# Layer 1's attention with its splits and sums on VectorE instead of GpSimd, and the clip mask made as bytes by VectorE from six load buffers

### What does this kernel compute?

```python
# layer 0: scaled dot-product attention, 4 heads of 64
scores = clip(q @ k.T / 8, -10, 10)
scores = where(adj == 0, -10, scores)
x = layernorm(x + layernorm(softmax(scores) @ v @ Wo.T + bo + x) * gamma + beta)
# layer 1: graph attention, 4 heads of 64
q = (x @ W).reshape(N, 4, 64)
e = leaky_relu(e_src[:, None] + e_dst[None, :], 0.2)     # per head
attn = softmax(where(adj > 0, e, NEG_INF))
out = layernorm(x + elu(attn @ q))
```

### Which lines change?

In the projection VectorE writes edge bits straight into the bytes of the clip mask, for every four pieces turns them with one word operation (`turn_to_clip`), and ScalarE has no part in the mask; the adjacency has six load buffers instead of four. In layer 1 GpSimd keeps only the last step of the norm. The products, casts, subtractions and sums run on VectorE: for head 0 in four pieces ahead of the units that use them, for the next heads within units 5 to 7 of the pass before. VectorE makes one sign row, the first; ScalarE makes all others. The exponential of the ELU moves from unit 4 to 6, its addition from 6 to 7.

```diff
-    A_RING, L_RING = 4, 4
+    A_RING = 6
+
+    MASK_PIECES = 4
...
-            def take_mask(n):
...
                                          ).then_inc(high_ready, 1)
-                    if slot >= 1:
-                        for n in range(first_piece[slot - 1], first_piece[slot]):
-                            take_mask(n)
...
-                if n >= L_RING:
-                    dve.wait_ge(mask_ready, n - L_RING + 1)
-                nc.vector.tensor_scalar(lowered[n % L_RING][:], adj_in[n % A_RING][:], 0.0, -2 * RAW_CLIP, ALU.is_equal,
-                                        ALU.mult).then_inc(lowered_ready, 1)
+                nc.vector.tensor_scalar(l0.clip_mask[:, r * PIECE:(r + 1) * PIECE, g * QG:(g + 1) * QG],
+                                        adj_in[n % A_RING][:], 0.0, EDGE_BITS, ALU.not_equal, ALU.mult
+                                        ).then_inc(nonzero_ready, 1)
...
+
+            def turn_to_clip(n):
+
+                g, r = pieces[n]
+                rows = slice((r + 1 - MASK_PIECES) * PIECE, (r + 1) * PIECE)
+                words = l0.clip_mask[:, rows, g * QG:(g + 1) * QG].bitcast(I32)
+                dve.wait_ge(nonzero_ready, n + 1)
+                nc.vector.tensor_scalar(words, words, MINUS_CLIP_WORD, None, ALU.bitwise_xor).then_inc(mask_ready, 1)
...
                     for n in range(first_piece[slot], first_piece[slot + 1]):
                         take_edges(n)
+                        if n % MASK_PIECES == MASK_PIECES - 1:
+                            turn_to_clip(n)
...
     LEVELS = NT.bit_length() - 1
 
-    SUM_STEPS = LEVELS + 1
-    PREP_STEPS = 4 + SUM_STEPS
-
-    FIRST_SPLITS = (slice(0, PAIR), slice(PAIR, 2 * PAIR))
-    FIRST_TILES = FIRST_SPLITS[-1].stop
...
+    PIECES = (slice(0, PAIR), slice(PAIR, 2 * PAIR), slice(2 * PAIR, 4 * PAIR), slice(4 * PAIR, NT))
 
     def by_vector(u, j2):
 
         n, q = units[u]
-        shared = q % (2 if passes[n][2] == NT else 4) == 1
-        return (shared or u == 0) and j2 == 1
+        return u == 0 and j2 == 1
...
-            def prepare(h):
...
-            def split_rest():
...
-                prepare(h)
...
-                if n == 0 and q < len(FIRST_SPLITS):
-                    pe.wait_ge(first_split, q + 1)
-                if n == 0 and PAIR * q == FIRST_TILES:
-                    pe.wait_ge(rest_step, 4)
-                if q == (0 if h > 0 else UNITS - 1):
-                    pe.wait_ge(split_ready, h + 1)
+                if n == 0:
+                    for k, tiles in enumerate(PIECES):
+                        if PAIR * q == tiles.start:
+                            pe.wait_ge(low_ready, k + 1)
+                if h > 0 and q == 0:
+                    pe.wait_ge(low_ready, len(PIECES) + h)
+                if q == UNITS - 1:
+                    pe.wait_ge(totals_ready, h + 1)
                 pe.wait_ge(negative_ready, u + 1)
...
+            def take_products(h, tiles, side):
+
                 count = tiles.stop - tiles.start
-                values = l1.v1[:, 0, tiles, 2:VW + 1]
+                factor = l1.factors[:, h, side, tiles].unsqueeze(2).to_broadcast([P, count, DV])
+                if side == 0 and h > 0:
+                    dve.wait_ge(low_ready, len(PIECES) + h - 1)
+                nc.vector.tensor_tensor(product[:, side, tiles], l1.v1[:, h, tiles, 2:VW + 1], factor, ALU.mult
+                                        ).then_inc(product_ready, 1)
...
+            def take_low(h, tiles):
+                i = h % 2
+                if h >= 2:
+                    dve.wait_ge(matrices_used, UNITS * (h - 1))
+                nc.vector.tensor_tensor(low[i][:, :, tiles], product[:, :, tiles], high[i][:, :, tiles], ALU.subtract
+                                        ).then_inc(low_ready, 1)
+
+            def split_piece(k):
+
+                tiles = PIECES[k]
                 for side in range(2):
-                    factor = l1.factors[:, 0, side, tiles].unsqueeze(2).to_broadcast([P, count, DV])
-                    nc.vector.tensor_tensor(product[:, side, tiles], values, factor, ALU.mult).then_inc(first_step, 1)
-                dve.wait_ge(first_step, 3 * n + 2)
-                nc.vector.tensor_copy(high[0][:, :, tiles], product[:, :, tiles]).then_inc(first_step, 1)
-                dve.wait_ge(first_step, 3 * n + 3)
-                nc.vector.tensor_tensor(low[0][:, :, tiles], product[:, :, tiles], high[0][:, :, tiles], ALU.subtract
-                                        ).then_inc(first_split, 1)
+                    take_products(0, tiles, side)
+                dve.wait_ge(product_ready, 2 * (k + 1))
+                nc.vector.tensor_copy(high[0][:, :, tiles], product[:, :, tiles]).then_inc(high_cast, 1)
+                dve.wait_ge(high_cast, k + 1)
+                take_low(0, tiles)
+
+            def cast_high(h):
+
+                i = h % 2
+                if h >= 2:
+                    dve.wait_ge(matrices_used, UNITS * (h - 1))
+                dve.wait_ge(product_ready, 2 * (len(PIECES) + h))
+                nc.vector.tensor_copy(high[i][:], product[:]).then_inc(high_cast, 1)
+
+            def split_head(h):
+                dve.wait_ge(high_cast, len(PIECES) + h)
+                take_low(h, slice(0, NT))
+
+            def sum_tiles(h):
+
+                values = l1.v1[:, h, :, 2:VW + 1]
+                if h > 0:
+                    dve.wait_ge(totals_ready, h)
+                for level in range(LEVELS):
+                    width = TH >> level
+                    pairs = ((values[:, 0:width, :], values[:, width:2 * width, :]) if level == 0 else
+                             (tile_sums[:, 0:width, :], tile_sums[:, width:2 * width, :]))
+                    if level > 0:
+                        dve.wait_ge(summed, LEVELS * h + level)
+                    nc.vector.tensor_tensor(tile_sums[:, 0:width, :], *pairs, ALU.add).then_inc(summed, 1)
+
+            def cast_totals(h):
+                i = h % 2
+                if h >= 2:
+                    dve.wait_ge(bank_summed, first_bank[h - 1])
+                dve.wait_ge(summed, LEVELS * (h + 1))
+                nc.vector.tensor_copy(total_high[i][:], tile_sums[:, 0, :]).then_inc(totals_cast, 1)
+
+            def split_totals(h):
+                i = h % 2
+                dve.wait_ge(totals_cast, h + 1)
+                nc.vector.tensor_tensor(total_low[i][:], tile_sums[:, 0, :], total_high[i][:], ALU.subtract
+                                        ).then_inc(totals_ready, 1)
 
             def take_sign(u, j2):
...
-            FINISH = {1: add_sides, 2: invert, 3: divide, 4: add_positive, EXP_AT + 2: add_exponential}
+            FINISH = {1: add_sides, 2: invert, 3: divide, 4: add_positive, UNITS - 1: add_exponential}
...
-            split_first(0)
+            split_piece(0)
             for u, (n, q) in enumerate(units):
                 if u == 0:
                     take_matrices(u)
-                    split_first(1)
+                    split_piece(1)
+                if u == 2:
+                    split_piece(2)
+                if u == 3:
+                    split_piece(3)
+                if u == UNITS - 3:
+                    sum_tiles(0)
+                    cast_totals(0)
+                    split_totals(0)
                 if u + 1 < len(units):
                     for j2 in range(PAIR):
...
                 if n >= 1 and q in FINISH:
                     FINISH[q](n - 1)
+                if n + 1 < H:
+                    if q == SPLIT_AT:
+                        take_products(n + 1, slice(0, NT), 0)
+                        take_products(n + 1, slice(0, NT), 1)
+                    if q == SPLIT_AT + 1:
+                        cast_high(n + 1)
+                        sum_tiles(n + 1)
+                        cast_totals(n + 1)
+                    if q == SPLIT_AT + 2:
+                        split_totals(n + 1)
+                        split_head(n + 1)
...
-EXP_AT = 4
+EXP_AT = 6
+SPLIT_AT = 5
```

More of the change, by code:

```diff
@@ L39 @@
 ONE_IN_F8 = 56.0
+EDGE_BITS = -32.0
+MINUS_CLIP_WORD = 0xB0B0B0B0 - (1 << 32)
 FACTORS = 4
@@ L163, in project_layer0 @@
         bv = sb("bv", [P, F], F32)
-        upper = sb("upper", [P, 1], F32)
+        table_in = sb("table_in", [P, 1], F32)
         table_first = sb("table_first", [P, 1], F32)
@@ L169, in project_layer0 @@
         adj_in = [sb(f"adj_in{i}", [P, PIECE, QG], I32) for i in range(A_RING)]
-        lowered = [sb(f"lowered{i}", [P, PIECE, QG], BF16) for i in range(L_RING)]
         qk_ps = [ps(f"qk_ps{i}", [P, STEP], F32) for i in range(QK_BANKS)]
@@ L196, in project_layer0 @@
         no_edge_ready = sem("no_edge_ready")
-        lowered_ready = sem("lowered_ready")
+        nonzero_ready = sem("nonzero_ready")
         mask_ready = sem("mask_ready")
@@ L285, in keep_whole @@
                 nc.gpsimd.tensor_copy(l0.whole[:, n - 1:n + 1, :, 0:DH], v_sum[n % 2][:]).then_inc(v_whole, 1)
-            nc.gpsimd.memset(upper[:], RAW_CLIP)
```

(33 more changed lines are left out.)

### What does the profiler show before the change?

The page is one execution under the profiler, slowest core; times in us unless marked ns, Lnnn a source line. Parts: engine busy times, 40 slices in busy tenths (PEclk is TensorE's granted clock), DMA queues, the critical chain, the costliest instruction groups (busy, mean ns, idle before and its releaser), DMA issues. The chain is left out here.

```text
span 579.5 us, 18801 instructions; the slowest of 8 cores (567.9 to 579.5 us)
## 1 busy us (share of the span) xinstructions
PE 486.2 (84%) x8129; PEld 379.4 (65%) x8129; DVE 493.2 (85%) x817; ACT 403.7 (70%) x776; POOL 373.2 (64%) x279
## 2 busy tenths in 40 slices
PE   5969765999999999999899897685588699599990
PEld 2535331577777777777577775575478589589990
DVE  1687686899999999999699789829999998997995
ACT  2575575899999999999699623639744087092954
POOL 1464262899999999999699676503996931920012
PEclk9998997999999999999899899887798799799995
DMA  8988992000000000005100000001002002000004
GB/s 202 289 196 254 259 229 86 2 2 3 2 3 2 2 3 2 3 3 168 49 3 2 2 1 1 1 1 76 2 3 75 2 3 77 2 3 5 4 5 145
DMA packets 19313, 31.44 MB, mean 54 GB/s; under 512 B 3296, under 2 KB 9120, under 8 KB 18848
## 3 DMA queue, kind: packets, MB, share of 16 engines
q1 hardware_dynamic: 18208, 28.15, 17.1%
q0 software_dynamic: 1024, 2.10, 1.3%
HBM read 26.02 MB, written 2.13 MB: 49 GB/s over the span
## 5 line engine op out<-in xcount | busy, mean ns | idle before, releaser
L644 POOL TENSOR_TENSOR attend_rest<-attend_probs 128x1024 f16<-128x1024 f32 (+1 forms) x128 | 211.1, 1681 | 17.0 <-ACT attend_probs L568 16.9
L593 DVE SCALAR_TENSOR_TENSOR attend_probs<-attend_s_ps,layer_clip_mask 128x1024 f32<-128x1024 f32 x128 | 156.6, 1225 | 16.6 <-PE attend_s_ps L527 16.6
L1266 PE MATMUL attend_acc<-attend_high,attend_positive 128*128 128x65 bf16 x1024 | 138.9, 198 | 33.2 <-DVE attend_negative L1368 33.1
L568 ACT ACTIVATE attend_probs<-attend_probs 128x1024 f32<-128x1024 f32 x128 | 143.6, 1121 | 10.9 <-DVE attend_probs L593 10.7
L527 PE MATMUL attend_s_ps<-staging_memory,layer_k_parts 128*128 128x512 f16 x512 | 134.0, 386 | 7.5 <-PEq L155 6.8
L1266 PE MATMUL attend_acc<-attend_low,attend_positive 128*128 128x65 f16 x1024 | 138.8, 199 | 0.0
L1266 PE MATMUL attend_acc<-attend_high,attend_negative 128*128 128x65 bf16 x1024 | 138.6, 198 | 0.0
L1266 PE MATMUL attend_acc<-attend_low,attend_negative 128*128 128x65 f16 x1024 | 138.5, 199 | 0.0
L1266 PEld LDWEIGHTS attend_acc<-attend_high,attend_positive 128*128 128x128 fp8e4 x1024 | 103.6, 101 | 35.0 <-DVE attend_negative L1368 22.1
L577 ACT ACTIVATE attend_o_ps<-attend_o_ps,attend_inverse 128x64 f32<-128x64 f32 x448 | 105.2, 347 | 2.4 <-DVE attend_inverse L600 2.4
L1266 PEld LDWEIGHTS attend_acc<-attend_low,attend_negative 128*128 128x128 fp8e4 x1024 | 103.1, 101 | 0.0
(11 more groups left out here) (136 smaller groups left out, 939.1 us busy)
## 6 DMA issues: line engine op xcount, KB each, us to landing
project_adj_in<-adjT SPq DMA_DIRECT2D x32, 512.0 KB, 8.0
project_xT_in<-xT SPq DMA_DIRECT2D x4, 512.0 KB, 8.7
layer_k_parts<-project_k_split POOLq DMA_DIRECT2D x32, 64.0 KB, 6.7
staging_memory<-in_x SPq DMA_DIRECT2D x4, 512.0 KB, 13.0
attend_src_row<-src_rows SPq DMA_DIRECT2D x2, 1024.0 KB, 5.6
out<-staging_memory SPq DMA_DIRECT2D x4, 512.0 KB, 3.2
layer_src_row<-src_rows SPq DMA_DIRECT2D x1, 1024.0 KB, 4.6
project_wkT<-in_Wk SPq DMA_DIRECT2D x1, 256.0 KB, 3.4
```

The lines of the kernel that those rows point to most:

```text
L568: nc.scalar.activation(probs[u % P_RING][:], probs[u % P_RING][:], ACT.Exp, bias=EXP_BIAS, scale=SCALE).then_inc(probs_ready, 1)
L593: nc.vector.scalar_tensor_tensor(out=probs[u % P_RING][:], in0=s_ps[u % S_RING][:], scalar=-RAW_CLIP, in1=l0.clip_mask[:, KT * j:KT * (j + ...
L644: nc.gpsimd.tensor_tensor(rest[u % P_RING][:, :, start:], words[:, :, start:], halves[:, :, 2 * start + 1::2], ALU.subtract).then_inc(rest ...
L1266: mm = nc.tensor.matmul(to[:, side * DV:(side + 1) * DV], sides[side][:, j2, cols], part[:, side, PAIR * q + j2, :], start=start, stop=Fal ...
```

### What were the times without the change?

| what | before |
|---|---|
| time, median of 3 runs | 579.9 us (576.35 to 595.34) |
| profiled execution, its own time | 581.42 us |
| its span, slowest of 8 cores (567.9 to 579.5) | 579.5 us |
| PE busy | 486.2 us (84%) |
| DVE busy | 493.2 us (85%) |
| ACT busy | 403.7 us (70%) |
| POOL busy | 373.2 us (64%) |
| span 415:425, PE / DVE / POOL busy, PE clock | 10.00 / 10.00 / 9.70 us, 0.87 |
| span 455:465, the same | 8.06 / 10.00 / 9.76 us, 0.66 |
| span 475:485, the same | 10.00 / 10.00 / 0.00 us, 1.00 |
| SyncE waited for `const_edge_bytes` before adjacency loads | 63.5 us |

### Did it help?

Change in run time: -6.8%.

The kernel after takes 541.1 us (median of 4, from 536.44), the kernel before 579.07 us on the same chip: a ratio of 0.9317, with a 95% interval of 0.927 to 0.9363, about 39 us less. In some executions the cores of one die show a lower clock and the time is longer; the ratios leave those out. The profiled execution took 536.44 us, its span is 534.7 us (core 0; the cores lie between 525.4 and 534.7).

A forecast was written before the change was run, and what follows sets the result against it. The prediction took layer 1's full passes to be bound by VectorE, and VectorE by GpSimd. Savings of 23 us in layer 1 and 4 us in the projection took 579.9 us to 553 us, range 539 to 566.

The forecast's parts named there:

- two terms too small: The forecast's two savings: 23 us in layer 1's attention passes and 4 us in the projection.
- VectorE bounds the full passes, through GpSimd: Layer 1's full passes: VectorE sets their time, held up by GpSimd; a 1.22 us matrix takes 5.15 us beside GpSimd's float32 work.
- VectorE comes out ahead although it takes on the splits and sums: Layer 1's full passes: VectorE loses stretching and all sign rows but one, gains splits (8 us) and sums; 35.5 us against 42.3.
- ScalarE makes all sign rows just under VectorE's pace, and TensorE's clock does not stay low: Layer 1's full passes: 16 sign rows of 1.99 us take ScalarE 32 us, plus a 1 us exponential, just under VectorE's 35.5.
- the forecast's rival: Layer 1's full passes: ScalarE and VectorE alternate, TensorE's clock stays at half; about 577 us in all; within 2%: chance 0.07.
- A full pass of 35.5 us, so 7 us saved in passes 2 and 3, 9 in pass 1, 23 us for layer 1: Layer 1: 16 matrices of 1.22 us, 8 us of split, some 8 us of sums, division and additions; half passes unchanged.
- 4 us in the projection, because bandwidth may allow little: Projection: earlier loads cut VectorE's 31.3 us adjacency wait, eight word operations of about 1.2 us come on top; 4 us saved.
- The way to end not faster, with ScalarE and VectorE alternating: Layer 1's full passes: sign rows and VectorE's chain do not overlap, passes stay at 42 us, the time at about 577 us.

### Why was the prediction right, and two terms too small?

The forecast was 553 us and the time 541.1: 39 us gained instead of 27, with the mechanism as forecast and two terms of the sum too small.

The main cause is that GpSimd's arithmetic and VectorE's matrix operations took turns instead of running side by side, in passes that VectorE paced; about 30 of the 39 us come from layer 1's attention, where the change ended that and took the sign rows off VectorE, and about 10 from the projection. Added to the changed kernel as work that nobody uses, GpSimd's old arithmetic lengthened layer 1's attention from 156.9 to 197.0 us and brought the time from 541.1 back to 577.9 us. In the kernel before, 23 `positive` and 23 `negative` matrices averaged 2.154 and 1.708 us against 1.22 undisturbed, 33 us of stretching in the stretch from 400 us on; sign rows and divisions add some 7 us. The groups of the kernel before, 400 to 580 us:

```profile
L1363 DVE TENSOR_TENSOR attend_positive<-attend_sign,const_edge_bytes 128x1024 int32<-128x1024 int32 x23 | 49.5, 2154 | 0.1
L1368 DVE TENSOR_TENSOR attend_negative<-attend_positive,const_edge_bytes 128x1024 int32<-128x1024 int32 x23 | 39.3, 1708 | 0.0
```

- *VectorE bounds the full passes, through GpSimd.* Right. In the kernel before, each of the 34 matrices, sign rows and divisions of layer 1 that took more than 1.3 us ended 1.08 or 1.09 us after a GpSimd operation had ended, whatever its own start. The matrices and divisions read two inputs from SBUF, the on-chip memory of the engines; sign rows, which read one tensor, were held too (up to 2.95 us instead of 1.28). This bears out the Trainium skill, "SBUF — State Buffer", section "SBUF: two separate sides": the pair of ports that VectorE and GpSimd share is an exclusive lock, held for a whole instruction by whichever starts first, which concerns VectorE operations with two SBUF inputs or in a mode that uses two ports. In which mode a sign row runs no trace here shows.
- *VectorE comes out ahead although it takes on the splits and sums.* Right. It lost some 40 us of stretching and 18 us of sign rows (12 of 1.28, 4 of 0.75) and gained about 30 us of splits and sums, of which a head costs 8: by these -28 us, and its busy time in the stage did fall from 172.0 to 143.7. Quieting GpSimd alone is not the whole gain. Layer 1 took 187.7 us before and 156.9 after; with GpSimd quiet but the sign rows left with VectorE it took 175.3, and with the rows moved but GpSimd still at work 178.4 (568.3 us in all). So neither half of the change gives half of the 31 us by itself, and the moved rows are worth 9 us beside a working GpSimd and 18 beside a quiet one. Beside the working GpSimd VectorE, rid of its rows, waited 13.8 us for ScalarE's (0.2 us in the kernel before, 0.5 in the kernel after).
- *ScalarE makes all sign rows just under VectorE's pace, and TensorE's clock does not stay low.* Right, but with no margin left. The rows still take 1.99 us, and ScalarE is busy all 33.00 us of the second pass, VectorE 32.18. The granted clock of the second and third passes, which the forecast's rival put at half, was 0.92 in the mean before the change already; it rose to 1.00, full speed, as TensorE's waits for matrices shrank from 33.1 to 9.9 us over the stage.
- *A full pass of 35.5 us, so 7 us saved in passes 2 and 3, 9 in pass 1, 23 us for layer 1.* Too small. Passes 2 and 3 came to 33.3 and 31.9 us and the stage gave 30 us (548.8 us with layer 1's part alone). The durations of VectorE's 42 operations do add up to 35.4 us in the second pass (33.9 in the third, where three matrices are already the half-wide ones of the half pass behind it). But they overlap: operations of 1.22 us start every 1.14 us, which takes 2.8 us off the second pass, and waits add back 0.8. This agrees with the Trainium skill, "Perfetto Trace Analysis", section "Optimizing Scalar/DVE Operations", where the write-acknowledgement part of a profiled duration overlaps with the next instruction.
- *4 us in the projection, because bandwidth may allow little.* Too small. It gave about 10 us, and the buffers made it: with four of them and everything else changed, layer 0's attention began at 98.0 us (median of the cores), as before the change (97.3), and with six at 86.2. Whether six would do it with the mask still made by way of ScalarE was not run. From 30 to 70 us the slowest core's DMA moved 305 to 313 GB/s with six buffers and 218 to 234 with four, so loads in flight had been short and not bandwidth. From 30 us on VectorE, busy 20.00 of every 20 us, now sets the stage. The eight word operations, priced at 1.2 us, took 0.68.
- *The way to end not faster, with ScalarE and VectorE alternating.* It did not come: VectorE waited for sign rows 0.5 us in all.

### What carries over to other kernels?

Where VectorE is the full engine, look at its mean durations beside the smallest of the same form: a mean of 2.15 us over a minimum of 1.21 says that it waits inside its operations, and the profile's waits do not show it (here 0.2 us for sign rows). Work that looks free on another engine is then to be weighed by what it takes from VectorE: here 75 us of GpSimd work cost layer 1 40 us, and the same work on VectorE itself about 30. When a load ring is always waiting for its consumer and the consumer for loads, two more buffers are worth a try before memory is called the limit.

### What did the runs show of the hardware?

The duration of a GpSimd operation also holds its wait for VectorE. In the run with the added arithmetic its subtraction of 2080 elements began at 408.31 and took 4.99 us, but the matrix of VectorE before it ended only at 409.30, so about 4.0 us were its own. A cast of 65 elements took GpSimd 1.12 us beside matrices in the kernel before (at 417.45) and 0.24 us in that run beside VectorE operations as small (at 417.68).

The VectorE operations here that read one of two inputs from PSUM, the memory that TensorE writes, were not stretched. In layer 0's attention all 128 `attend_probs` of the kernel before took 1.215 to 1.226 us, beside a GpSimd that works almost throughout with operations of 1.68 us in the mean, and two bank additions that began at 447.74 in the kernel before, 0.26 us after GpSimd had begun a product, took 0.48 us together, as they do with GpSimd quiet.
